# Expert weights split into two buffers by step parity, one branch per step, spread row scatters, and norms moved to ScalarE and GpSimd

**Profile.** One profiled execution on the slowest core, in us unless ns is written; L12 is line 12 of the kernel. 1 busy time (PEld: TensorE's weight loads), 2 busy tenths in 40 slices (PEclk: granted clock), 3 DMA queues, 4 the chain that ended last, 5 costly groups with the idle time before them and its releaser, 6 DMA issues. The chain is left out here.

```text
span 1381.1 us, 25384 instructions
## 1 busy us (share of the span) xinstructions
PE 1178.9 (85%) x8066; PEld 1101.1 (80%) x8067; DVE 761.6 (55%) x1859; ACT 522.7 (38%) x938; POOL 280.3 (20%) x319
## 2 busy tenths in 40 slices
PE   6999999999999999999988886585867677888873
PEld 5898998889889898888988886585867576888872
DVE  5674566655666556664686663454455344444331
ACT  3432535324353244533535351443343233332221
POOL 2000003104031040301312244121222122222220
PEclk9999999999999999999999988798988888998996
DMA  4000000001000010000404445443333322222227
GB/s 149 1 31 1 1 1 32 31 5 61 3 32 31 4 63 1 32 1 13 139 21 109 128 126 147 148 107 93 100 95 90 92 45 77 47 45 50 46 38 247
DMA packets 70493, 85.74 MB, mean 62 GB/s; under 512 B 11504, under 2 KB 61808, under 8 KB 70256
## 3 DMA queue, kind: packets, MB, share of 16 engines
q1 hardware_dynamic: 56816, 66.08, 15.2%
q0 software_dynamic: 13440, 17.32, 7.2%
HBM read 55.18 MB, written 29.25 MB: 61 GB/s over the span
## 5 line engine op out<-in xcount | busy, mean ns | idle before, releaser
L1730 PE MATMUL ps<-w2s,hs 128*128 128x256 f32 x1728 | 274.2, 298 | 151.7 <-DVE hs L1694 151.5
L1730 PEld LDWEIGHTS ps<-w2s,hs 128*128 128x128 f32 x1728 | 243.9, 206 | 158.5 <-issue 78.8
L1730 PE MATMUL ps<-xt,w1s 128*128 128x256 f32 x1746 | 272.6, 295 | 0.0
L1730 PEld LDWEIGHTS ps<-xt,w1s 128*128 128x128 f32 x1746 | 243.0, 203 | 0.0
L1049 ACT ACTIVATE h<-ps,b1t 128x256 f32<-128x256 f32 x288 | 133.4, 476 | 182.3 <-PE ps L1730 89.7
L762 POOL DMA_INDIRECT acc_rows<-y_w,now_s x72 | 120.3, 1671 | 363.1 <-ACT y_w L1069 225.8
L1692 DVE CAST hs<-h 128x256 fp32r<-128x256 f32 x288 | 85.1, 295 | 192.5 <-DVEq L1677 105.8
L1694 DVE TENSOR_TENSOR hs<-h,hs 128x256 fp32r<-128x256 f32 x288 | 123.7, 430 | 9.9
L1730 PE MATMUL ps<-xs,wh 128*128 128x512 f32 x384 | 121.2, 397 | 1.4 <-issue 1.4
L1730 PEld LDWEIGHTS ps<-vk,pr 128*128 128x128 f32 x768 | 96.0, 190 | 4.4 <-DVE pr L1513 2.0
L1730 PE MATMUL ps<-vk,pr 128*128 128x256 f32 x768 | 97.2, 282 | 1.8 <-DVE pr L1513 1.8
(11 more groups left out here) (234 smaller groups left out, 1749.3 us busy)
## 6 DMA issues: line engine op xcount, KB each, us to landing
w1r<-in_w SPq DMA_DIRECT2D x13, 1024.0 KB, 5.0
w2r<-in_w SPq DMA_DIRECT2D x13, 1024.0 KB, 7.8
xg<-sorted_rows SPq DMA_DIRECT2D x38, 272.0 KB, 2.9
b2t<-in_b SPq DMA_DIRECT2D x36, 128.0 KB, 2.9
xn<-in_x SPq DMA_DIRECT2D x4, 1024.0 KB, 4.9
acc_rows<-r_out SPq DMA_DIRECT2D x4, 1024.0 KB, 4.8
rows<-acc_rows SPq DMA_DIRECT2D x8, 512.0 KB, 7.9
out_tokens<-cols_out SPq DMA_DIRECT2D x8, 512.0 KB, 8.6
```

The lines of the kernel that those rows point to most:

```text
L1730: ins = t.matmul(out, left[l], right[r], start=first and n == 0, stop=last and n == 2, **more)
```

**Old kernel.**

| what | value |
|---|---|
| median of 3 runs | 1383.49 us (1379.65 to 1385.64) |
| the profiled execution's own time | 1382.92 us |
| its span from first to last instruction | 1381.1 us |
| TensorE busy | 1178.9 us, 85% of the span |
| VectorE, ScalarE, GpSimd busy | 761.6, 522.7, 280.3 us |
| mean granted TensorE clock | 0.93 of full speed |
| weight loads (`w1r`) | 13, of 1 MB; median 5.0 us from issue to landing |
| attention, four images | 0 to about 717 us |
| unrolled steps | about 717 to 852 us |
| loop of steps | about 852 to 1343 us |

**Computes.**

```python
x = _L0_conv_ref(x, ...)                      # group norm, 1x1 q/k/v, softmax attention, out + xn
t = _to_tokens(x)                             # (4, 1024, 256)
t = t + _L1_attn_ref(_ln_t(t), ...)           # q = x + silu(x W1) W2, then aW..., softmax over axis 1
t = t + _L1_ffn_ref(_ln_t(t), ...)
x = _from_tokens(t, x)

def _L1_ffn_ref(x, gate_w, w1, b1, w2, b2, ln_g, ln_b):
    xf = (_layernorm(x) * ln_g + ln_b).reshape(B * S, D)
    probs = softmax(xf @ gate_w)
    dispatch_w, expert_idx = top_k(probs, 2)
    combine = sum(one_hot(expert_idx, E) * dispatch_w[..., None], axis=1)
    out = 0
    for e in range(E):                        # w1[e]: 256 x 1024, w2[e]: 1024 x 256
        out = out + combine[:, e:e + 1] * (gelu(xf @ w1[e] + b1[e]) @ w2[e] + b2[e])
    return x + out
```

**Modification.**

- The split weights get a buffer for each parity of the step, and all eight pieces of a split are made in the step before the one that uses them. ScalarE makes one piece after each chunk's Gelu, from chunk 0 on.
- "Fresh" now compares a step's expert with the one two steps before, since that step's split sits in the same buffer. The weights of steps 0 and 1 are always loaded.
- ScalarE and VectorE have one branch per step (split for the next step or not) in place of two nested ones.
- TensorE waits once per step for the first four pieces, and not piece by piece.
- The last image's norms are made by ScalarE (`normal`) and GpSimd (`affine`) in steps 0 and 1, and not by VectorE (`tail_xf`); the pieces of its routing lie up to 9 chunks later.
- The scatters of rows in images 1 to 3 are issued one or two tiles at a time, after softmax tiles of the second attention.

```diff
-        w1s = [es(f"w1s{i}", [P, KC, FF], F32R) for i in range(2)]
-        w2s = [es(f"w2s{i}", [P, FC, C], F32R) for i in range(2)]
+        w1s, w2s = [halves("w1s0", [P, KC, FF])], [halves("w2s0", [P, FC, C])]
...
+        w1s.append(halves("w1s1", [P, KC, FF]))
+        w2s.append(halves("w2s1", [P, FC, C]))
...
-        W_AT = {1: 0, 3: 1, 4: 2, 5: 3, 6: 4, 7: 5}
-        LATE_AT = {0: 2, 3: 3}
+        W_AT = {0: (0,), 1: (1,), 3: (2,), 4: (3,), 5: (4,), 6: (5,), 7: (6, 7)}
...
-        XF_AT = {(0, 4): (0,), (0, 5): (1,), (0, 6): (2,), (0, 7): (3,), (1, 0): (4,), (1, 1): (5,), (1, 2): (6,), (1, 4): (7,)}
+        NORMAL_AT = {(0, 6): 0, (1, 1): 1}
+        AFFINE_AT = {0: (0, 1)}
...
             def expert_load(s, n, u):
-                sp.wait_ge(wl_act, at(s, LATE, -LATE))
+                sp.wait_ge(ws_act, at(s, 8, -8))
                 sp.sem_inc(sp_held, 1)
-                sp.wait_ge(wl_dve, at(s, LATE, -LATE))
+                sp.wait_ge(ws_dve, at(s, 8, -8))
...
             gather(1, 1, True)
-            fresh_load(1, 1, 0)
+            weights(1, expert(1))
...
-                    send_rows(b - 1, range(NT))
+                    for i, tiles in enumerate(((0,), (1, 2), (3,), (4, 5), (6,), (7,))):
+                        pool.wait_ge(p2_exp, at(b, NT, i + 1))
+                        send_rows(b - 1, tiles)
...
+                        for h in AFFINE_AT.get(s, ()):
+                            affine(B - 1, h)
...
+            def w_piece(s, n, u, f):
+                first = isinstance(s, int) and s < 2
+                if f % 4 == 0:
+                    act.wait_ge((w1_in, w2_in)[f // 4][n], at(u, 16, 16))
+                    if not first:
+                        act.wait_ge((h_mm, y_mm)[f // 4], at(s, FC, -FC))
+                c = slice(f % 4 * 512, (f % 4 + 1) * 512)
+                hi = (w1s, w2s)[f // 4][n][0][:, :, :].rearrange("p a b -> p (a b)")
+                a.copy(hi[:, c], (w1r, w2r)[f // 4][:, n, c]).then_inc(ws_act, 1)
...
-                    with act.If(fresh_at(s)):
-                        with act.If(fresh_at(s + 1)):
-                            chunks(i, n, True, True)
-                        with act.Else():
-                            no_pieces(s)
-                            chunks(i, n, True, False)
-                    with act.Else():
-                        no_late(s)
-                        with act.If(fresh_at(s + 1)):
-                            chunks(i, n, False, True)
...
+                        with act.If(fresh_at(s + 1)):
+                            chunks(i, n, True)
                         with act.Else():
+                            act.wait_ge(ws_act, at(s, 8, 8))
+                            act.sem_inc(ws_act, 8)
+                            chunks(i, n, False)
...
-                step(v.tensor_tensor(fresh[:, 1:A_STEPS], expert_f[:, 1:A_STEPS], expert_f[:, 0:A_STEPS - 1],
+                step(v.tensor_tensor(fresh[:, 2:A_STEPS], expert_f[:, 2:A_STEPS], expert_f[:, 0:A_STEPS - 2],
...
-                if f in W_READY:
...
+                if f == 0:
+                    pe.wait_ge(ws_dve, at(s, 8, 4))
```

More of the change, by code:

```diff
@@ L240, in hybrid_block_kernel, with halves @@
         es("to_64", [P, 16])
-        w1s = [es(f"w1s{i}", [P, KC, FF], F32R) for i in range(2)]
-        w2s = [es(f"w2s{i}", [P, FC, C], F32R) for i in range(2)]
+        def halves(name, shape):
+            return [es(f"{name}{i}", shape, F32R) for i in range(2)]
+        w1s, w2s = [halves("w1s0", [P, KC, FF])], [halves("w2s0", [P, FC, C])]
         w1r = es("w1r", [P, 2, KC * FF])
         w2r = es("w2r", [P, 2, FC * C])
+        w1s.append(halves("w1s1", [P, KC, FF]))
+        w2s.append(halves("w2s1", [P, FC, C]))
         y_w = es("y_w", [P, 2, SUB, C])
-        es("past_qk_tok", [P, 8192 + 2048 - 16])
+        es("past_tok", [P, 2048 - 16])
         h32 = es("h32", [P, 4, STEP])
@@ L361, in hybrid_block_kernel @@
         ws_dve = signal("ws_dve")
-        wl_act = signal("wl_act")
-        wl_dve = signal("wl_dve")
         g_in = [signal(f"g_in{n}") for n in range(2)]
@@ L411, in hybrid_block_kernel @@
         EARLY = {4: (0, 1), 5: (2, 3), 6: (4, 5), 7: (6, 7)}
-        W_PIECES = ((0, 0), (0, 1), (1, 0), (0, 2), (1, 1), (0, 3))
-        W_AT = {1: 0, 3: 1, 4: 2, 5: 3, 6: 4, 7: 5}
-        LATE_AT = {0: 2, 3: 3}
[L417 to L424, removed]
-        XF_AT = {(0, 4): (0,), (0, 5): (1,), (0, 6): (2,), (0, 7): (3,), (1, 0): (4,), (1, 1): (5,), (1, 2): (6,), (1, 4): (7,)}
[L426 to L438, removed]
+        W_AT = {0: (0,), 1: (1,), 3: (2,), 4: (3,), 5: (4,), 6: (5,), 7: (6, 7)}
+        STATS_AT = {(0, 1): 0, (0, 3): 1}
+        NORMAL_AT = {(0, 6): 0, (1, 1): 1}
+        AFFINE_AT = {0: (0, 1)}
+        TURN_AT = {(1, 4): 0, (1, 7): 1, (2, 2): 2, (2, 5): 3}
+        COLUMNS_AT = {(1, 7): 0, (2, 2): 1, (2, 5): 2, (3, 0): 3}
+        GATE_TILES_AT = {(3, 0): (0, 1), (3, 1): (2, 3), (3, 2): (4, 5), (3, 3): (6, 7)}
+        READ_AT = (3, 5)
+        TOPS_AT = {(3, 6): (0, 1, 2), (3, 7): (3, 4, 5), (4, 0): (6, 7)}
+        CHOOSE_AT = (4, 1)
+        RANKS_AT = (4, 3)
+        EXP_AT = (4, 5)
+        SLOTS_AT = (4, 6)
+        WEIGH_AT = (4, 7)
+        TABLE_AT = {(5, 1): 0, (5, 3): 1, (5, 5): 2}
+        ROWS_AT = {5: (0, 1), 6: (2, 3), 7: (4, 5), 8: (6, 7)}
+        STREAM_AT = {(5, 1): 0, (5, 5): 1, (6, 1): 2, (6, 5): 3, (7, 1): 4, (7, 5): 5, (8, 1): 6, (8, 5): 7}
         FOLDS = (SQ, VO, VA, QA, KA, VB)
@@ L522, in no_weights @@
             def no_weights(n, u):
-                if not (isinstance(u, int) and u == 0):
-                    sp.wait_ge(w1_in[n], at(u, 16, 0))
+                sp.wait_ge(w1_in[n], at(u, 16, 0))
                 sp.sem_inc(w1_in[n], 16)
-                if not (isinstance(u, int) and u == 0):
-                    sp.wait_ge(w2_in[n], at(u, 16, 0))
+                sp.wait_ge(w2_in[n], at(u, 16, 0))
                 sp.sem_inc(w2_in[n], 16)
@@ L563, in expert_load @@
                 biases(n, e)
[L565 to L569, removed]
             weights(0, expert(0))
@@ L584, in steps @@
                     gather(s + 2, n, False)
-                    if isinstance(i, int) and s == 3:
-                        rows_of(B - 1)
             for i in range(LOOP_AT):
                 steps(i, i == 0)
+            rows_of(B - 1)
             sp.wait_ge(tab_b, 1)
@@ L822, in normal @@
             def normal(b, h):
+                act.wait_ge(tl_out, at(b, 6, 3 * h + 3))
                 if h == 0:
@@ L951, in image @@
                         for piece in EARLY.get(i, ()):
[L952 to L970, removed]
+                            w_piece(0, 0, 0, piece)
+            def w_piece(s, n, u, f):
[7 more added lines that the diff above has]
+                a.copy(hi[:, c], (w1r, w2r)[f // 4][:, n, c]).then_inc(ws_act, 1)
             for k in range(KC):
@@ L994, in on @@
             def on(s, f):
-                if s in (1, 2) and f in STREAM_AT[s]:
-                    stream(B - 1, STREAM_AT[s][f])
+                if (s, f) in NORMAL_AT:
+                    normal(B - 1, NORMAL_AT[s, f])
+                if (s, f) in STREAM_AT:
+                    stream(B - 1, STREAM_AT[s, f])
                 if (s, f) in COLUMNS_AT:
@@ L1008, in steps, with chunks @@
                     s = i * 2 + n
-                    if isinstance(i, int) and s == 0:
-                        act.wait_ge(b_in[n], 32)
-                        with act.If(fresh_at(1)):
-                            chunks(i, n, False, True)
-                        with act.Else():
-                            no_pieces(s)
-                            chunks(i, n, False, False)
-                        continue
-                    act.wait_ge(b_in[n], at(i, 32, 32))
-                    with act.If(fresh_at(s)):
-                        with act.If(fresh_at(s + 1)):
-                            chunks(i, n, True, True)
-                        with act.Else():
-                            no_pieces(s)
-                            chunks(i, n, True, False)
-                    with act.Else():
-                        no_late(s)
-                        with act.If(fresh_at(s + 1)):
[L1027 to L1040, removed]
+                    act.wait_ge(b_in[n], at(i, 32, 32))
+                    if isinstance(i, int):
+                        chunks(i, n, True)
+                    else:
+                        with act.If(fresh_at(s + 1)):
+                            chunks(i, n, True)
+                        with act.Else():
+                            act.wait_ge(ws_act, at(s, 8, 8))
+                            act.sem_inc(ws_act, 8)
+                            chunks(i, n, False)
+            def chunks(i, n, split):
                 s = i * 2 + n
@@ L1050, in chunks @@
                                  bias=b1t[:, n, f:f + 1]).then_inc(h_act, 1)
[L1051 to L1054, removed]
+                    if split:
```

(90 more changed lines are left out.)

**Estimate beforehand.** The prediction took expert steps that bring new weights to be bound by the chain of gather, load and first piece, not by TensorE. Its terms, 24 + 8 + 12 + 3 - 14 = 33 us, gave 1416 us, range 1393 to 1438 us.

**Effect.** Run time went up by 0.83%.

The changed kernel takes 1394.79 us (median of 10 runs, 1392.68 to 1396.69) against 1383.51 us before (1379.65 to 1387.88, 10 runs on the same chips). The ratio is 1.0083, 95% interval 1.0069 to 1.0097: slower by 0.8%, about 11 us, where 33 us had been forecast. The profiled execution took 1392.59 us, its span is 1390.6 us.

A forecast was written before the change was run, and what follows sets the result against it.

The forecast's parts named there:

- the chain from the gather over the load to ScalarE's first piece: In expert steps bringing new weights, this wait, not TensorE, was said to bind; TensorE stands 8.82 us, the step takes 21.4 us.
- the extra loads: In the expert steps, 22 loads of weights instead of 13, priced at 24 us plus 8 us.
- three that fall on short steps: New loads for steps 3, 8 and 12, claimed to cost 8 us each, 24 us together.
- five that fall on a turn of the loop: New loads where the loop turns, which hides most of the wait: 1.5 us each, 8 us together.
- The two cases: New loads in expert steps: 8 us each on three short steps, 1.5 us each on five turns of the loop.
- the gain at the loop's turn: Removed branch where the loop turns without a load: 2.5 us saved in each of five or six turns, 14 us.
- The forecast's own way to the other side: Second branch costs VectorE and ScalarE 4 us at all 13 turns: 52 us against some 35, near 1366 us; faster: 0.06.
- The estimate of 1 us more for each of 12 steps that already had a load: Two more pieces and a Gelu between the load's landing and the weighting that releases the next gather: 12 us in all.
- The norms moved to ScalarE and GpSimd: GpSimd's norms were said to delay the first scatter by about 3 us, once.
- The scatters spread over the softmax tiles: In the attentions, where TensorE is nearly always busy, spreading GpSimd's row scatters was said to move nothing.

**Why the prediction of 1416 us was wrong in size.**

The direction was right and the median, 1394.79 us against 1383.51 us before, lies just inside the stated range (1393 to 1438 us); but the kernel became slower by 11 us where 33 us were forecast. That it lies inside the range at all is luck: a gain three times as large as forecast was partly taken back by a cost that the forecast did not have.

The main cause of the slowdown is what was forecast: comparing with the expert two steps before brings 22 loads of weights in place of 13, and a step with a load is held by the chain from the gather over the load to ScalarE's first piece, in which TensorE stands 7 us. The forecast gave the extra loads 32 us: 8 us for each of three that fall on short steps, and 1.5 us for each of five that fall on a turn of the loop. Put alone into the old code, eight of them made it slower by a ratio of 1.0245, 34 us; taken out of the new code, by leaving out part of the work, they made it faster by 59 us. The two cases were right as well. In the old code with these loads, one on a turn costs about 1 us there (19.8 us with it, 18.9 us without), one on a short step 5 to 8 us (20.1, 20.9 and 21.1 us for 14.6, 12.8 and 13.6 us). In the changed kernel the three short steps grew by 24.8 us in all, against the kernel before, and the five at turns by 4.2 us.

The step that failed is the gain at the loop's turn. The prediction took VectorE's 8.68 us wait there, supposed that the removed branch was 2.5 us of it, and put 14 us for five or six turns. Measured, the whole stall went: the last ten steps, which hold no load, took 159.4 us before and 117.6 us after, 42 us less, with gathers 11.3 to 13.0 us apart where they had alternated between 12.3 to 13.9 and 18.2 to 19.1 us. The reasoning had taken the branch for the cost. The runs put the amount of code in the loop in its place. The changed kernel with four copies of each step's code in the loop (one more branch with the same code in both arms, and nothing else changed) went back to alternating steps of 12.5 to 13.7 and 17.6 to 19.7 us and took 1439.09 us, ratio 1.0427; with an extra branch of the same condition but tiny arms it took 1391.89 us, and the last ten steps grew by 2 us in all. In the first of these the instruction queue brought 57 packets in the last ten steps, as many as in the kernel before; in the second, and in the changed kernel, none. The supposed 2.5 us were near what such a branch adds to VectorE's wait at a turn (from 0.97 to 3.3 us), but TensorE did not wait for it. The forecast's own way to the other side, that the change removes a stall of VectorE and ScalarE at every turn, came nearer to this, but it too gave the stall to the branch, and it was held unlikely. The new loads fill five of the freed turns, lengthen three short steps, and with the cost in the unrolled steps told below the kernel did not become faster. With the old number of loads (and so without part of the work) the new code took 1331.79 us, ratio 0.9655.

The Trainium skill, page "Runtime: NRT & Kernel Launch", section "Instruction fetch mechanics", says that a taken branch whose target lies outside the two pages of instructions at hand has to wait for a DMA to bring the target page. The traces agree: in the last ten steps VectorE waited 8.7 to 9.6 us at the turns before and 7.9 to 9.6 us with four copies, with 57 packets of instructions each; it waited 0.97 us after the change and 3.3 us with the small branch added, with none.

The estimate of 1 us more for each of 12 steps that already had a load, for two more pieces and a Gelu between the load's landing and the weighting of the result, was about right. In the loop the weighting starts 3.63 us after the first piece, against 2.2 to 2.8 us before, and the eight loop steps that load in both kernels take 21.3 us after and 20.6 us before, 0.7 us more each. Against the old code with the changed kernel's loads, where 14 loop steps load in both, only 0.2 us each is left (21.1 and 20.8 us); there the turn's stall still lies in every second step, and some of the weightings come late as well (3.7 to 4.0 us after the first piece).

A cost was overlooked, that is, put at nothing. In the unrolled steps the changed ScalarE code has no branch and makes its pieces in every step, so that its first piece waits for SyncE even where no weights come (4.81 us in one step). With the branch put back there the kernel took 1384.54 us, ratio 1.0023: 8 us less, so this one missing condition weighs 8 of the 11 us of the slowdown. The list of changes says that ScalarE has one branch per step; in the code that holds only in the loop, and the prediction looked only there.

The norms moved to ScalarE and GpSimd were given 3 us. The gather for step 2 comes 3.0 us later, and the next stretch, to the gather for step 4, is 3.4 us longer (25.3 against 21.9 us). The steps there also hold the load and split for step 1 and all pieces of the split for step 2, so the norms' own share was not measured and stays open, as does the loop's entry (36.3 us after, 32.5 us before). The scatters spread over the softmax tiles moved nothing that can be seen: TensorE is busy 168.67 us from 376 to 546 us in both kernels.

**What to carry to other kernels.**

A loop whose arms are copied for each case is paid for at every turn once its code has to be brought anew each time, here with four copies of a step's chunks and not with two; look at the instruction queue's packets in a stretch of steady steps, and at waits on an engine's own sequencer, before pricing a branch. A stall hides other waits that fall on it: a load cost about 4 us each beside the old turn stalls (34 us for eight) and 7 us each without them (59 us for eight), so gains and losses of one change are not to be priced separately. And read every `if` on a step that is unrolled: work that became unconditional can bring a wait along with it.

**What the runs showed of the hardware.**

The difference between a loop that brings its code anew and one that doesn't is sharp: 57 packets of instructions (0.47 MB) in ten steps or none, and about 8 us per turn of two steps (157.3 us with four copies and 117.6 us with two, for five turns). An executed branch with a small target costs little time beside it (1.0103 with one more branch per step on two engines, 1.0083 without), though VectorE's wait at a turn grows from 0.97 to 3.3 us. A stall also costs some time after it: when TensorE had stood 7.23 us in a step with a load, the next six products took 1.65 us, at a granted clock of 0.50 (1.2 of 2.4 GHz) from 995.9 to 997.6 us, where six of them take 0.84 to 0.95 us in the last steps, at a granted clock of 1.00 throughout.
